# A graph layer on one core: per-relation sums of two node blocks formed in one pass over the weights, in a ring of five segments

### What does this kernel compute?

```python
seg = edge_dst * R + edge_type
S   = segment_sum(x[edge_src], seg, N * R).reshape(N, R, D)
cnt = segment_sum(ones(E), seg, N * R).reshape(N, R)
agg = einsum('nrd,rdf->nf', S, relation_weights) + cnt @ rFeatures
deg = maximum(segment_sum(ones(E), edge_dst, N), 1)
h   = agg * deg ** -0.5
out = layernorm(x + relu(h + h @ loop_weight))
```

### What does the change do?

Blocks 0 to 45 are summed in 23 pairs: one matmul for each relation with the weight of that relation and the 256 columns of two segments. A pair's 41 wide matmuls lie over 31 slots; the pair of blocks 44 and 45 has 18 slots, block 46 has 14, and block 47 has three relations a slot for six slots and the rest in `drain`, as before. Block 48 is summed alone in `drain`, as before. The ring has five segments, and its clears stand in slots 8 and 9 of a block, ahead of slot 12, in place of 13 and 14. The gathered rows of the first 34 tiles use the fifth segment. Degrees are a one-column matmul on the ring's counts, laid beside the sums in PSUM; one ScalarE copy takes the sums of two blocks and both degrees, and the copies `cnt_sb` and `fin_sb` are gone. A block's layer norm comes a block later than before, and reads PSUM directly. The window positions are written by VectorE where they are read, without the DMA. The gathers are the same, in number and size.

```diff
-SEGS = 4
+SEGS = 5
+CLEAR_HEAD, CLEAR_TAIL = 8, 9
+NEXT_SEG = 12
 SUMS_FROM = 10
-SUMS_LATE = 9
-LAST_LATE = 8
-LAST_SUMS_FROM = 9
+SUMS_SLOTS = 31
 LAST_SHARE = 3
+PAIRED = 46
+SUMS = PAIRED // 2 + BLOCKS - PAIRED
...
+def sums_slots(g):
+
+    if g < PAIRED // 2 - 1:
+        first = slot_at(2 * g + 2, SUMS_FROM)
+        return first, first + SUMS_SLOTS
+    return {PAIRED // 2 - 1: (slot_at(LAST - 2, SUMS_FROM), slot_at(LAST - 1, 11)),
+            PAIRED // 2: (slot_at(LAST - 1, 11), slot_at(LAST, 8)),
+            PAIRED // 2 + 1: (slot_at(LAST, 9), USED)}[g]
+
+
+def relations_at(slot):
+
+    for g in range(SUMS - 1):
+        first, end = sums_slots(g)
+        if first <= slot < end:
+            if g == SUMS - 2:
+                return g, range((slot - first) * LAST_SHARE, (slot - first + 1) * LAST_SHARE)
+            n, at = end - first, slot - first
+            return g, range(COLS * at // n, COLS * (at + 1) // n)
+    return None, range(0)
+
+
+def fin_slot(c):
+
+    return {44: slot_at(LAST - 1, 16), 45: slot_at(LAST, 5), 46: slot_at(LAST, 11)}.get(c, slot_at(c + 4, 9))
...
-        raw = sb("raw", [P, RAW, D], F32)
+        raw = ring[:, 0:RAW, RAW_SEG * SEG:RAW_SEG * SEG + D]
...
+            def copy_sums(g):
+
+                act.wait_ge(sums_done, g + 1)
+                at_least(act, fin_done, blocks_of(g)[0])
+                at_least(act, ln, (blocks_of(g)[0] - 1) * LN_STEPS + 1)
+                n = len(blocks_of(g)) * (BLOCK + 1)
+                nc.scalar.copy(agg_sb[:, 0:n], agg_ps[g % 2][:, 0:n]).then_inc(agg_ready, 1)
...
-            def relations(rs, c):
-
-                seg = seg_start(pe, c)
+            def relations(rs, g):
+
+                if 0 in rs:
+                    pe.wait_ge(merged, blocks_of(g)[-1])
+                    if g == 0:
+                        pe.wait_ge(w_loaded, W_LOADS * 16)
+                    if g >= 2:
+                        pe.wait_ge(agg_ready, g - 1)
+                    for c in blocks_of(g):
+                        seg = c % SEGS * SEG
+                        nc.tensor.matmul(deg_in(agg_ps[g % 2], c), ring[:, R, seg:seg + BLOCK], ones[:, 0:1], start=True, stop=True)
                 for r in rs:
-                    ins = nc.tensor.matmul(sums_of(c), w[:, r, :], ring[:, r, bass.ds(seg, BLOCK)], start=(r == 0),
-                                           stop=(r == COLS - 1))
+                    ins = nc.tensor.matmul(sums_out(g), w[:, r, :], sums_in(g, r), start=(r == 0), stop=(r == COLS - 1))
...
-                nc.tensor.matmul(ps[:, D:D + 1], cnt_sb[:], ones[:, 0:1], start=True, stop=True)
-                nc.tensor.matmul(ps[:, 0:D], agg_sb[:], loop[:], start=True, stop=True).then_inc(fin_done, 1)
+                nc.tensor.matmul(fin_ps(c), agg_of(c), loop[:], start=True, stop=True).then_inc(fin_done, 1)
...
             def clear_head(i):
...
+                clear_wait(i)
+                at = (i + 1) % SEGS * SEG
+                nc.vector.tensor_copy(ring[:, :, at:at + WIN], zeros[:])
```

More of the change, by code:

```diff
@@ L93, with slot_at, sum_of, blocks_of @@
 assert 8 * (STAGE_BUFS - X_BUFS) <= 2 * COLS and 2 * D <= 2 * SEG
-assert USED > LAST * TPB + SUMS_FROM and R % W_LOAD == 0 and FREE_W % W_LOAD == 0
+assert RAW <= COLS and D <= SEG and PLAIN_BLOCKS < RAW_SEG
+assert R % W_LOAD == 0 and FREE_W % W_LOAD == 0
+def slot_at(i, k):
+    return i * TPB + k
+def sum_of(c):
+    return c // 2 if c < PAIRED else c - PAIRED + PAIRED // 2
+def blocks_of(g):
+    return (2 * g, 2 * g + 1) if g < PAIRED // 2 else (g + PAIRED // 2,)
+def sums_slots(g):
[16 more added lines that the diff above has]
+    return {44: slot_at(LAST - 1, 16), 45: slot_at(LAST, 5), 46: slot_at(LAST, 11)}.get(c, slot_at(c + 4, 9))
+FIN_STEPS = (4, 5, 6, 7, 8, 9, 10, 11, 12, 13, 14, 16)
+FIN_EVEN = {k: k - 6 for k in FIN_STEPS}
+FIN_TIGHT = {4: 1, 5: 1, 6: 2, 7: 2, 8: 3, 9: 3, 10: 4, 11: 4, 12: 4, 13: 5, 14: 5, 16: 5}
+FIN_FROM = {44: 1}
+IN_STEPS = 47
+def finish_slot(c, k):
+    after = FIN_TIGHT[k] + FIN_FROM.get(c, 0) if c >= 44 else FIN_EVEN[k]
+    return min(fin_slot(c) + after, BLOCKS * TPB - 1)
+def finishes_at(slot):
+    return [(c, k) for c in range(IN_STEPS) for k in FIN_STEPS if finish_slot(c, k) == slot]
+def fin_at(slot):
+    return [c for c in range(IN_STEPS) if fin_slot(c) == slot]
+def copies_at(slot):
+    return [g for g in range(SUMS - 2) if sums_slots(g)[1] == slot]
 def bank_users():
@@ L100, in bank_users @@
     for t in range(USED):
-        i, k = divmod(t, TPB)
         users.append(("tile", t))
[L103 to L106, removed]
+        users += [("fin", c) for c in fin_at(t)]
     return users + [("fin", LAST - 1)]
@@ L163, in build @@
         dst, typ = (piece(COLS_T).bitcast(I32) for _ in range(2))
-        head, head_next, head_seg, head_off, head_gap, blk_i, rounds, pos_2d = (
-            piece(POS)[0:BLOCKS].bitcast(I32) for _ in range(8))
+        head, head_next, head_seg, head_off, head_gap, blk_i, rounds = (
+            piece(POS)[0:BLOCKS].bitcast(I32) for _ in range(7))
         after = piece(TILES)
@@ L211, in fin_ps, with half_of, agg_of, deg_in @@
         def fin_ps(c):
-            return banks[BANK_OF["fin", c]][:, 0:D + 1]
+            return banks[BANK_OF["fin", c]][:, 0:D]
         agg_ps = [psum(f"agg_ps{h}", [P, BANK]) for h in range(2)]
-        def sums_of(c):
-            return agg_ps[c % 2 if isinstance(c, int) else 0][:, 0:BLOCK]
+        def half_of(c):
+            pair = blocks_of(sum_of(c))
+            return sorted(b % SEGS for b in pair).index(c % SEGS)
+        def agg_of(c):
+            return agg_sb[:, half_of(c) * BLOCK:(half_of(c) + 1) * BLOCK]
+        def deg_in(of, c):
+            at = len(blocks_of(sum_of(c))) * BLOCK + half_of(c)
+            return of[:, at:at + 1]
+        ring_segs = ring[:].rearrange("p r (s n) -> p r s n", n=SEG)
+        def sums_in(g, r):
+            first, last = blocks_of(g)[0] % SEGS, blocks_of(g)[-1] % SEGS
+            if first == last:
+                return ring_segs[:, r, first:first + 1, 0:BLOCK]
+            if first < last:
+                return ring_segs[:, r, first:last + 1, 0:BLOCK]
+            return ring_segs[:, r, last:first + 1:first - last, 0:BLOCK]
+        def sums_out(g):
+            n = len(blocks_of(g))
+            return agg_ps[g % 2][:, 0:n * BLOCK]
         free_banks = [b for b in range(BANKS) if b != BANK_OF["fin", LAST - 1]]
         last_agg_ps = banks[free_banks[0]][:, 0:LAST_ROWS]
-        last_fin_ps = banks[free_banks[1]][:, 0:D + 1]
+        last_fin_ps, last_deg_ps = banks[free_banks[1]][:, 0:D], banks[free_banks[1]][:, D:D + 1]
         g_prod_ps = banks[5]
@@ L411, in g_finish @@
         def g_finish(eng, step):
[L413 to L417, removed]
+            step(0)
+            with eng.Fori(1, BLOCKS - 2) as c:
+                step(c)
+            for c in range(BLOCKS - 2, BLOCKS):
+                step(c)
         block = ctx.enter_context(nc.Block())
@@ L594, in _, with step @@
             regs = [act.alloc_register(f"act_pos{k}") for k in range(TPB)]
-            def step(i, tiles, sums, late, fin):
-                if tiles and isinstance(i, int):
-                    act.wait_ge(pos_ready, 16)
+            def step(i):
                 for k in range(TPB):
-                    if tiles and k < tiles_of(i):
+                    if k < tiles_of(i):
                         t = i * TPB + k
@@ L602, in step @@
                             ahead, j = pair_ahead(i, k, HIGH_AHEAD)
-                            if isinstance(ahead, int) and ahead < PLAIN_BLOCKS:
+                            if ahead < PLAIN_BLOCKS:
                                 high(ahead, j)
[L605 to L610, removed]
+                        if i == 0 and k == 0:
+                            act.wait_ge(pos_ready, 1)
+                            act.wait_ge(ring_zero, len(CLEARS))
+                        if k == NEXT_SEG and 1 <= i < LAST:
+                            act.wait_ge(cleared, i)
+                        if k in HIGH_AT.get(i, ()):
                             stage_high_part(stage_of(STAGE_BUFS, HIGH_AT, i, k))
@@ L616, in step @@
                                        win_ps[bank_of(t)][:, :, 1:WIN]).then_inc(copied, 1)
[L617 to L657, removed]
+                    for g in copies_at(slot_at(i, k)):
+                        copy_sums(g)
+                    for c, at in finishes_at(slot_at(i, k)):
+                        finish(c, at)
+            def copy_sums(g):
[4 more added lines that the diff above has]
+                nc.scalar.copy(agg_sb[:, 0:n], agg_ps[g % 2][:, 0:n]).then_inc(agg_ready, 1)
@@ new lines, in finish @@
+            def finish(c, k):
+                if k == 5:
+                    act.wait_ge(ln, c * LN_STEPS + 1)
+                    nc.scalar.sqrt(deg_root[:], deg[:]).then_inc(rooted, 1)
+                if k == 10 and known_less(c, LAST):
+                    act.wait_ge(ln, c * LN_STEPS + 4)
```

(117 more changed lines are left out.)

186 lines of the change are left out of this document (66 added, 120 removed).

### Where does the old version spend its time?

How to read it: one execution, slowest core, us unless ns; L and a number is a source line. 1 busy time by engine, 2 the same in 40 slices (tenths; PEclk the granted TensorE clock), 3 DMA queues, 4 the chain that set the end, 5 groups by cost and what they waited for, 6 DMA issues and landing times.

```text
span 1076.7 us, 25380 instructions
## 1 busy us (share of the span) xinstructions
PE 966.4 (90%) x6713; PEld 858.2 (80%) x6713; DVE 737.3 (68%) x2570; ACT 524.2 (49%) x1119; POOL 797.1 (74%) x846
## 2 busy tenths in 40 slices
PE   3699998999999998999989989998899999989997
PEld 1389987878888887887878878887888888878887
DVE  7687776667666766676666667666766676667663
ACT  3565544444444454444544454445444544545542
POOL 7777777777777777777777777777777777777770
PEclk9889999999999999999999999999999999999999
DMA  8923334343433333343334334434343443333340
GB/s 275 318 71 109 109 111 116 109 112 112 116 109 112 113 111 113 111 113 112 113 112 115 110 113 112 114 111 111 114 112 112 112 113 111 113 111 112 113 113 25
DMA packets 66257, 127.18 MB, mean 118 GB/s; under 512 B 15828, under 2 KB 38446, under 8 KB 66110
## 3 DMA queue, kind: packets, MB, share of 16 engines
q0 software_dynamic: 39056, 105.51, 34.5%
q1 hardware_dynamic: 13022, 13.65, 3.9%
q10 hardware_dynamic: 14032, 6.35, 2.0%
HBM read 115.85 MB, written 9.60 MB: 117 GB/s over the span
## 4 chain that ended last, share of the span: by engine, by line
PE 48%; DMA 25%; POOL 14%; issue 7%; DVE 0%; POOLq 0%; ACT 0%; DVEq 0%
DMA rows<-x_parts,src 25%; PE win_ps L1055 25%; PE agg_ps L1067 21%; POOL rows L520 14%; PE win_ps L1093 1%; PE win_ps L1140 1%; PE win_ps L1047 1%; PE win_ps L1092 0%; POOL raw L527 0%; POOLq L519 0%; DMA raw<-x,src 0%; DVE hot_type L837 0%; PE win_ps L1144 0%; DVE hot L817 0%; DVE rows L813 0%
## 5 line engine op out<-in xcount | busy, mean ns | idle before, releaser
L520 POOL DMA_INDIRECT rows<-x_parts,src x780 | 742.8, 952 | 237.7 <-issue 160.3
L615 ACT COPY ring<-win_ps 128x451 f32 x831 | 466.4, 561 | 388.2 <-PE win_ps L1055 291.1
L1055 PE MATMUL win_ps<-hot,rows 128*128 128x480 f32 x1662 | 576.8, 432 | 72.9 <-DMA rows<-x_parts,src 64.5
L1067 PEld LDWEIGHTS agg_ps<-ring,w 128*128 128x128 f32 x3936 | 554.2, 191 | 41.7
L1067 PE MATMUL agg_ps<-ring,w 128*128 128x128 f32 x3936 | 562.2, 275 | 0.0
L949 DVE TENSOR_TENSOR ring<-ring,win_ps 128x41 f32 x831 | 188.9, 227 | 318.1 <-DMA rows<-x_parts,src 232.4
L817 DVE TENSOR_SCALAR hot<-iota,key_f 128x480 fp32r<-128x480 f16 x831 | 383.7, 462 | 1.0 <-issue 1.0
L1055 PEld LDWEIGHTS win_ps<-hot,rows 128*128 128x128 f32 x1662 | 255.6, 193 | 112.4 <-DMA rows<-x_parts,src 102.7
L1047 PEld LDWEIGHTS win_ps<-hot_node,hot_type 128*128 128x128 bf16 x831 | 77.3, 100 | 38.3 <-issue 17.5
L1047 PE MATMUL win_ps<-hot_node,hot_type 128*128 128x12 bf16 x831 | 86.0, 171 | 16.4 <-DVE ring L949 8.0
L527 POOL DMA_INDIRECT raw<-x,src x51 | 52.4, 1028 | 15.7 <-issue 14.3
(11 more groups left out here) (89 smaller groups left out, 233.9 us busy)
## 6 DMA issues: line engine op xcount, KB each, us to landing
rows<-x_parts,src POOLq DMA_INDIRECT x780, 2.8
x_parts<-x_out SPq DMA_DIRECT2D x6, 512.0 KB
x_parts<-ring SPq DMA_DIRECT2D x6, 512.0 KB, 7.0
out<-out_sb ACTq DMA_DIRECT2D x48, 64.0 KB
x_blk<-x ACTq DMA_DIRECT2D x47, 64.0 KB
w<-relation_w SPq DMA_DIRECT2D x8, 320.0 KB
x_in<-x SPq DMA_DIRECT2D x6, 256.0 KB, 7.2
ring<-x SPq DMA_DIRECT2D x6, 256.0 KB, 7.1
```

The lines of the kernel that those rows point to most:

```text
L520: pool.indirect_dma_start(rows[0:n, k].rearrange("p c d -> p (c d)").bitcast(F32), None, x_parts, bass.IndirectOffsetOnAxis(ap=src[0:n, t: ...
L615: nc.scalar.copy(ring[:, :, bass.ds(start + 1, WIN - 1)], win_ps[bank_of(t)][:, :, 1:WIN]).then_inc(copied, 1)
L1055: ins = nc.tensor.matmul(banks[bank_of(t)][:, 0:R * WIN], of[:, part], hot[:, t % HOTS], start=False, stop=(part == PARTS - 1), skip_group ...
L1067: ins = nc.tensor.matmul(sums_of(c), w[:, r, :], ring[:, r, bass.ds(seg, BLOCK)], start=(r == 0), stop=(r == COLS - 1))
```

### How long did it take before?

| | before |
|---|---|
| time, median of 3 runs | 1077.86 us (1077.72 to 1079.25) |
| time of the profiled execution | 1078.59 us |
| span in its profile | 1076.7 us |
| PE matmul busy | 966.4 us (90%) |
| PE weight load busy (overlaps PE) | 858.2 us (80%) |
| POOL busy | 797.1 us (74%) |
| DVE busy | 737.3 us (68%) |
| ACT busy | 524.2 us (49%) |
| chain that ended last | PE 48%, DMA 25%, POOL 14%, issue 7% |

### What happened to the run time?

New time over old: 1.0119, so slower.

The changed kernel took 1091.14 us (median of six runs, 1090.15 to 1093.48) against 1078.56 us before (also six): a ratio of 1.0119, interval 1.0106 to 1.0132. On a second chip it was 1085.84 against 1076.18 us, 1.0088 (1.0071 to 1.0105). It is slower by about 1% and outside the range of the prediction. The profiled execution took 1086.39 us, with a span of 1084.3 us, 7.6 us over that of before. The medians lie 12.6 us apart, so the trace shows only the lower part of the loss.

What follows compares the result with a forecast made beforehand. Gather issue on POOL was taken to bound the kernel. From 1077.9 us, 1.5 us of lateness at the last tile was added and 0.3 us taken off for the drain: 1079.1 us, between 1076.2 and 1083.0 us.

Steps and rivals of the forecast that it cites:

- What bounds the kernel: Gather issue on POOL, one every 1.25 us from 2.86 to 1050.19 us, sets the pace; the change leaves it alone.
- The saving on TensorE: Relations on TensorE: 0.43 us against 0.46 us wide, about 1 us per pair of blocks, all turning into waiting for rows.
- a degree matmul: In the drain after the last tile: same relations as before, less one degree matmul (0.2 us); the sum takes off 0.3.
- The debt of the last pair: Blocks 44 and 45, 41 wide relations in 18 slots: 1.47 us a slot, so TensorE falls some 4 us behind.
- its repayment: The following 21 slots, about 1.17 us each, give back about 2.5 us; TensorE reaches the last tile about 1.5 us late.
- the tightened steps: Three layer norms' steps and loop-weight matmuls share the late slots, lag isn't won back: 1082.5 us; slower by over 0.2%: 0.30.

### Why was the prediction wrong?

The prediction was 1079.1 us, most likely no change. The measured time was 1091.1 us beside 1078.6 us before, about 1.2% slower, and 0.9% on a second chip. The main cause is the layer norms of blocks 44, 45 and 46, whose steps fall due in the last block's slots: with TensorE's overloaded slots relieved, leaving those norms out took the loss from 0.67% to 0.09%, 6.2 us, and the prediction's sum had nothing for them.

**What bounds the kernel: right.** The prediction held that the issue of the gathers on POOL sets the pace, at one gather every 1.25 us, and that the change leaves it alone. POOL was busy for 797.1 us before and after, and the last gather began at 1050.19 and 1050.01 us in the two traces. In traces of other variants it began up to 1.8 us later (1052.00 us with the bank copied out); the gathers of that trace had fallen behind in the first 140 us.

**The saving on TensorE: right.** It was put at 0.03 us a relation (0.46 to 0.43 us for two blocks), all of it to be lost in waiting for rows. The prediction gives no source for the 0.43 us, but the trace bears it out. In the chain of waits after, two wide relations take 0.86 us:

```profile
1021.86 0.86 PE agg_ps L1130 x4
1022.72 0.44 PE win_ps L1113 x2
```

With the pairs kept and the disturbances of the end taken out (17 wide matmuls and three blocks' norms left out) the kernel took 1077.6 us against 1076.5 us before; with every block summed alone it took 1077.6 us against 1076.6 us. So the pairing brought nothing that the end could show. The sum also took 0.3 us off the drain for a degree matmul that the text puts at 0.2 us, which changes nothing. The Trainium skill, TensorE: Matmul & The Clock Gate, section "Step-by-step: what each phase is for", says that the next weights load while a matmul runs. By that, sharing one weight load between 256 columns can save little; the trace agrees, 0.43 against 0.46 us.

**The debt of the last pair: mechanism right, its repayment mis-sized.** A pair's sum can start only when its second block is merged, so its first block's sum is a block late. At the end the pair of blocks 44 and 45 gets 18 slots in place of 31. The prediction said that TensorE falls 4 us behind there and wins 2.5 us back in the following 21 slots. The trace shows slightly more, 4.7 us (from 1.9 to 6.6 us behind the gather). The way back was mis-sized. With the layer norms of blocks 44 to 46 left out, so that nothing else disturbs TensorE, it was 6.9 us behind after the 18 slots and 5.1 us at the last tile, 2.6 us more than with the overload relieved as well (2.5 us). In time the overloaded slots alone cost 3.6 us (0.42% against 0.09% above the kernel before), where 1.5 us was forecast. The sum counted 1.17 us a slot against 1.25 us and a free slot, and left out what else stands in the same slots: three loop-weight matmuls (0.22 us each, by the start of the next instruction) and the degree matmuls of block 46.

**The step that failed: the sum had no term for the layer norms.** The prediction named the tightened steps only as a way to a slower time, at 1082.5 us and bound up with the lag. They are the main cause, and don't need the lag. Before, the norms of blocks 44 and 45 had one step a slot, and that of block 46 ran in the drain, beside its matmuls. Because the pairs finish late, all three are now squeezed into the last 16 slots, twelve steps in five slots each, up to three a slot. Such steps for block 46 alone did no such harm: they are still there with every block summed alone, at 0.11% over the kernel before. With the overloaded slots relieved (17 of 41 wide matmuls left out) the kernel was still 0.67% slower than before; with those three blocks' norms left out as well (and the bank copied out, below) it was 0.09% slower. The difference, 0.58% or 6.2 us, is the largest share of the loss; the two runs were on different chips, each beside the kernel before, and the difference is uncertain by some 0.2%. That it is the tightness of the steps, and not their being there at all, is argued: no run keeps the pairs and spreads the steps out. It has three parts in the traces:

- The bank. The layer norm now reads PSUM itself, and TensorE may not start the tiles that reuse the bank before that read. It stood 1.52 and 2.38 us for it. The read from PSUM does no harm by itself: it is there too with every block summed alone, at 0.11%. A ScalarE copy that freed the bank at once removed both waits.
- The merges, in which VectorE joins the overlap of two blocks before a sum. VectorE is held up by ScalarE's copies and ScalarE by VectorE's steps, and VectorE came late to them: TensorE waited 1.21 and 0.74 us with the bank copied and the overload relieved.
- The clock. After a stall the granted clock fell. The windows of the kernel after, 1050 to 1070 us (PEclk, the granted clock as a share of full speed, is the number ahead of the last two):

```profile
1050.00:1060.00 10.00, 7.38 (x45) 6.39 (x45) 5.22 (x22) 3.44 (x9) 0.88 (x1) 0.83 0.09 27
1060.00:1070.00 10.00, 10.00 (x88) 9.87 (x87) 3.86 (x18) 3.21 (x8) 0.00 (x0) 1.00 0.08 21
```

Before, both windows are at 1.00. Behind the 2.38 us stall a tile with its three relations took 2.07 us (1055.37 to 1057.44), against 1.11 us at 1059.36: TensorE at 1.2 in place of 2.4 GHz (the window from 1056 to 1058 us is at 0.50). That is about 1.0 us for that tile. The next, with a loop-weight matmul, took 1.92 us against 1.47 us at 1046.61 us: 0.45 us.

How ScalarE and VectorE hold each other up is plain in the run with the overload relieved: ScalarE idle for 2.13 us ahead of a 0.20 us square root, with a tile's ring copy queued behind it. The Trainium skill, Perfetto Trace Analysis, section "Tensor Engine Instruction (MATMUL, LD_WEIGHTS)", calls these two engines "strict FIFO"; the trace agrees, as the copy starts only when the root is done (1042.24 after 1042.02 + 0.20 us).

What stays open: the exact share of the bank against that of the merges. With the overload relieved, copying the bank out moved the ratio from 1.0067 to 1.0048, and those intervals overlap. With the bank copied out, leaving the norms out still took the loss from 0.48% to 0.09% (4.2 us) with the overload relieved, and from 0.65% to 0.42% with it whole; each of these steps is uncertain by some 0.2%, and they too compare chips. The waits themselves, in the traces, are certain. It also stays open why the loss was 1.19% on one chip and 0.88% on another. Part of the spread shows in a second trace of the changed kernel, which took 1089.42 us: its last gather began 1.2 us later, and behind the same 2.38 us stall the granted clock was at 0.50 in all three windows of 2 us from 1056 to 1062 us, where the first trace has one such window. No execution of 1090 us or more was traced.

### What carries over to other kernels?

When work is batched (two blocks at once), it becomes due later, and at the end of the kernel the deferred part has to fit into what is left: count there both the throughput of the engine that does it and every short chain that hangs on its results. Where an engine's queue is in order, a small step that waits for another engine delays everything behind it; with two or three such steps a slot, chains of instructions of 0.2 to 0.4 us cost 6 us here. And a tensor read directly in PSUM saves a copy, but holds the bank until the whole chain in front of that read is done.

### What did the runs show of the hardware?

A relation's two 128-column matmuls take 0.23 us, and so do two of 106 columns (52 in 5.97 us, 50 in 5.81 us): 106 columns in place of 128 saved nothing. At 256 columns the pair takes 0.43 us, against 0.46 us for twice 128. So a second weight load for the same 256 columns cost only 0.03 us.

After a stall of TensorE of 2.4 us the granted clock was 0.83 over 10 us. With 17 wide matmuls left out it fell to 0.50 over 2 us after stalls of 2.62 and 1.81 us. After the changed kernel's own stall of 1.52 us it stayed at 1.00, and so it did with the overload relieved and the bank copied out, where the longest wait in the last block was 1.2 us:

```profile
1040.00:1050.00 10.00, 8.12 (x61) 7.20 (x60) 6.62 (x26) 3.72 (x10) 7.67 (x8) 1.00 0.43 117
1050.00:1060.00 10.00, 9.70 (x79) 9.06 (x79) 4.87 (x24) 5.12 (x12) 0.39 (x1) 1.00 0.09 26
```

A lower clock in the middle of the kernel cost nothing that could be seen. With the pairs, the overload relieved and the norms left out, the mean granted clock of an execution was 0.972 to 0.984, against 0.984 to 0.991 before (0.83 from 490 to 510 us in the trace, 1.00 before), and the time was 0.09% longer, with an interval that touches zero: there the gathers set the pace.
